# A kernel of eight layers on 8 cores: two heads in the two halves of the rows, products of zeros while TensorE waits, and single waits for the first weights

## The edit

1. Latent attention: QH, QL, KH and KL hold the two heads of a pair in the two halves of the rows, without zeros. A matmul contracts over the 64 rows of one head, and the matmuls of a pair's two heads alternate and write two banks. The negated maxima are added by one matmul for each head over 512 columns (`sel` by `nm`). ScalarE writes high parts with one instruction for a tile instead of two (three for k), VectorE the low part of q with one instead of two, and GpSimd no longer clears QH and QL.
2. `keep_running(bank, n)` puts n matmuls of a BF16 tile of zeros (128x128 by 128x256) ahead of waits of TensorE. There are 370 of them in the program: 68 in the first attention, 34, 39 and 34 in the three mixtures, 78 in the latent attention, 20 in the scan, 26 in the window attention and 71 in the FP4 MLP.
3. The first block: `a0_w` is loaded by ScalarE's queue, the loads have semaphores of their own, VectorE splits the weights, and the latents start with the high parts.

```diff
         nc.all_engine_barrier()
         self.group_sems = []
 
+    def keep_running(self, bank, n):
+
+        for _ in range(n):
+            self.nc.tensor.matmul(bank[:, 0:T], self.still[:, 0:P], self.still[:], start=True, stop=True)
+
 
 
         nc, I = self.nc, self.ins
-        xt_loaded, x_high = self.semaphore("xt_loaded"), self.semaphore("x_high")
-        self.x_loaded, self.x_low = self.semaphore("x_loaded"), self.semaphore("x_low")
+        xt_loaded, self.still_set = self.semaphore("xt_loaded"), self.semaphore("still_set")
+        self.ident_loaded, self.x_loaded = self.semaphore("ident_loaded"), self.semaphore("x_loaded")
+        self.x_high, self.x_low = self.semaphore("x_high"), self.semaphore("x_low")
         xt_in = self.X[:].rearrange("p n d -> p (n d)")
 
         def sync(sp):
             sp.dma_start(xt_in, I["xt"]).then_inc(xt_loaded, 16)
             first.sync(sp)
-            sp.dma_start(self.idF[:], I["ident"]).then_inc(self.x_loaded, 16)
+            sp.dma_start(self.idF[:], I["ident"]).then_inc(self.ident_loaded, 16)
             sp.dma_start(self.id2[:], I["ident2"]).then_inc(self.x_loaded, 16)
             sp.wait_ge(self.x_low, 1)
             sp.dma_start(self.X[:], I["x"].rearrange("(n p) d -> p n d", p=P)).then_inc(self.x_loaded, 16)
 
         def gpsimd(pool):
+            pool.memset(self.still[:], 0.0).then_inc(self.still_set, 1)
             pool.memset(self.mhalf[:], -0.5)
             first.gpsimd(pool)
 
         def scalar(act):
+            first.scalar(act, 0)
             act.wait_ge(xt_loaded, 16)
-            act.activation(self.XH[:], xt_in, ACT.Copy).then_inc(x_high, 1)
-            first.scalar(act)
+            act.activation(self.XH[:], xt_in, ACT.Copy).then_inc(self.x_high, 1)
+            first.scalar(act, 1)
 
         def vector(dve):
-            dve.wait_ge(x_high, 1)
+            first.vector(dve, 0)
+            dve.wait_ge(self.x_high, 1)
             dve.tensor_tensor(self.XL[:], xt_in, self.XH[:].bitcast(F32), ALU.subtract).then_inc(self.x_low, 1)
-            first.vector(dve)
+            first.vector(dve, 1)
 
         return Engines(sync, gpsimd, scalar, first.tensor, vector)
         uh, ul = sb("uh", [DL, NU], F32R), sb("ul", [DL, NU], F32R)
         wout, bout, one_row = sb("wout", [P, D]), sb("bout", [1, KC * D]), sb("one_row", [1, P])
         vec, cs = sb("vec", [P, 6]), sb("cs", [P, 2 * T])
-        w_loaded, loaded, split, w_low = sem("weights_loaded"), sem("constants_loaded"), sem("weights_split"), sem("weights_low")
+        w_loaded, up_loaded, tables_loaded, loaded = (sem("weights_loaded"), sem("raising_loaded"), sem("tables_loaded"),
+                                                      sem("constants_loaded"))
+        w_high, w_low, up_high, up_low = sem("weights_high"), sem("weights_low"), sem("raising_high"), sem("raising_low")
 
         def setup_sync(sp):
-            for dst, src in ((w_in, "a0_w"), (up_in, "a0_up")):
-                sp.dma_start(dst[:], I[src]).then_inc(w_loaded, 16)
-            rest = ((wout, "a0_wout"), (bout, "a0_bout"), (vec, "a0_vec"), (cs, "a0_cs"), (one_row, "one_row"))
-            for dst, src in rest:
+            sp.dma_start(up_in[:], I["a0_up"]).then_inc(up_loaded, 16)
+            for dst, src in ((vec, "a0_vec"), (cs, "a0_cs")):
+                sp.dma_start(dst[:], I[src]).then_inc(tables_loaded, 16)
+            for dst, src in ((wout, "a0_wout"), (bout, "a0_bout"), (one_row, "one_row")):
                 sp.dma_start(dst[:], I[src]).then_inc(loaded, 16)
 
-        LOADED = 16 * 5
-
-        def setup_scalar(act):
-            act.wait_ge(w_loaded, 32)
-            act.activation(wh[:], w_in[:], ACT.Copy)
-            act.activation(uh[:], up_in[:], ACT.Copy).then_inc(split, 1)
-
-        def setup_vector(dve):
-            dve.wait_ge(split, 1)
-            dve.tensor_tensor(wl[:], w_in[:], wh[:].bitcast(F32), ALU.subtract)
-            dve.tensor_tensor(ul[:], up_in[:], uh[:].bitcast(F32), ALU.subtract).then_inc(w_low, 1)
+        TABLES, LOADED = 16 * 2, 16 * 3
+
+        def setup_scalar(act, part):
+            if part == 0:
+                act.dma_start(w_in[:], I["a0_w"]).then_inc(w_loaded, 16)
+            else:
+                act.wait_ge(up_loaded, 16)
+                act.activation(uh[:], up_in[:], ACT.Copy).then_inc(up_high, 1)
+
+        def setup_vector(dve, part):
+            if part == 0:
+                dve.wait_ge(w_loaded, 16)
+                dve.tensor_copy(wh[:], w_in[:]).then_inc(w_high, 1)
+                dve.wait_ge(w_high, 1)
+                dve.tensor_tensor(wl[:], w_in[:], wh[:].bitcast(F32), ALU.subtract).then_inc(w_low, 1)
+            else:
+                dve.wait_ge(up_high, 1)
+                dve.tensor_tensor(ul[:], up_in[:], uh[:].bitcast(F32), ALU.subtract).then_inc(up_low, 1)
 
         setup = Engines(setup_sync, idle, setup_scalar, idle, setup_vector)
 
...
                     act.activation(lat_h[s][:], bB[s][0:DL, 0:T], ACT.Identity, bias=vec[0:DL, 2:3]).then_inc(lat_half[s], 1)
@@ -392,14 +411,24 @@
             def tensor(pe, ahead):
                 load.tensor(pe)
                 ahead(pe)
-                pe.wait_ge(self.x_low, 1)
-                pe.wait_ge(w_low, 1)
+                pe.wait_ge(self.still_set, 1)
+                self.keep_running(ps[7], 20)
 
                 def x_parts(s):
                     return self.XH[:, s * T:(s + 1) * T], self.XL[:, s * T:(s + 1) * T]
 
-                def latent(s):
-                    mm3(nc, bB[s][0:DL, 0:T], wh[:, 2 * D:NW], wl[:, 2 * D:NW], *x_parts(s)).then_inc(lat_ps[s], 1)
+                def latents():
+                    down_h, down_l = wh[:, 2 * D:NW], wl[:, 2 * D:NW]
+                    pe.wait_ge(self.x_high, 1)
+                    pe.wait_ge(w_high, 1)
+                    for s in range(S):
+                        nc.tensor.matmul(bB[s][0:DL, 0:T], down_h, x_parts(s)[0], start=True, stop=False)
+                    pe.wait_ge(w_low, 1)
+                    for s in range(S):
+                        nc.tensor.matmul(bB[s][0:DL, 0:T], down_l, x_parts(s)[0], start=False, stop=False)
+                    pe.wait_ge(self.x_low, 1)
+                    for s in range(S):
+                        nc.tensor.matmul(bB[s][0:DL, 0:T], down_h, x_parts(s)[1], start=False, stop=True).then_inc(lat_ps[s], 1)
 
                 def queries(s):
                     mm3(nc, bA[s][:, 0:T], wh[:, 0:D], wl[:, 0:D], *x_parts(s))
...
                                              start=False, stop=(t == KC - 1))
                     m.then_inc(tail[s].y_ps, 1)
 
-                for s in range(S):
-                    latent(s)
+                latents()
                 queries(0)
+                pe.wait_ge(up_low, 1)
                 keys(0)
                 queries(1)
                 keys(1)
-                pe.wait_ge(self.x_loaded, 48)
-                pe.wait_ge(loaded, LOADED)
+                pe.wait_ge(self.ident_loaded, 16)
                 turn_tokens(0)
                 turn_tokens(1)
                 for s in range(S):
                     raised(s, 2, bB[s][:, T:2 * T]).then_inc(v_ps[s], 1)
+                self.keep_running(vtok_bank, 12)
                 sum_scores(0)
                 for s in range(S):
                     turn_values(s)
@@ -482,15 +516,18 @@
                 blend(0)
                 project(0)
                 blend(2)
+                self.keep_running(bA[0], 14)
                 tail[0].pe(pe)
                 project(1)
+                self.keep_running(bA[0], 16)
                 tail[1].pe(pe)
+                self.keep_running(bA[0], 6)
 
             def vector(dve, ahead):
                 load.vector(dve)
                 v = nc.vector
                 link = Chain(dve, dchain)
-                dve.wait_ge(loaded, LOADED)
+                dve.wait_ge(tables_loaded, TABLES)
                 cos, sin = cs[:, 0:T], cs[:, T:2 * T]
                 for s in range(S):
...
@@ -858,6 +894,8 @@
                     m.then_inc(v_ps, 1)
 
                 def gates_turned():
+                    if not rms:
+                        self.keep_running(ps[bR if router == "mlp" else bG], 16 if router == "mlp" else 10)
                     pe.wait_ge(g_done, 1)
                     for t in range(NTILE):
                         m = nc.tensor.transpose(ps[bR][0:2 * GK, t * P:(t + 1) * P], G[:, t, :, :].rearrange("p u k -> p (u k)"),
@@ -900,10 +938,12 @@
                 else:
                     route()
                 if rms:
+                    self.keep_running(ps[bO[1]], 5)
                     pe.wait_ge(rn_done, 1)
                     for t in range(NTILE):
                         m = nc.tensor.transpose(ps[bG][:, t * P:(t + 1) * P], xn[:, t, :], self.idF[:])
                     m.then_inc(rnt_ps, 1)
+                    self.keep_running(ps[bO[1]], 10)
                 for k in range(NU + LAG):
                     if k < NU:
```

(141 more changed lines are left out.)

## What the kernel has to compute

```python
x = x_in                                          # [16, 256, 128]
h = layernorm(x) * ln_scale + ln_bias
c_q, c_kv = h @ w_down_q.T, h @ w_down_kv.T       # 64 wide each
q = rope((c_q @ w_up_q.T).reshape(b, s, 16, 64))  # 16 heads of 64
k = rope((c_kv @ w_up_k.T).reshape(b, s, 16, 64))
v = (c_kv @ w_up_v.T).reshape(b, s, 16, 64)
attn = softmax(q @ k.T / 8)                       # per head, 256 x 256
out = (attn @ v) @ w_out.T + x
```

## Baseline

| | before |
|---|---|
| median of 3 runs | 551.03 us (551.01 to 556.12) |
| the profiled execution's own time | 554.34 us |
| its span on the slowest core (core 1) | 552.6 us |
| spans of the 8 cores | 546.1 to 552.6 us |
| mean granted TensorE clock, 8 cores | 0.854 to 0.882 |
| busy PE / DVE / ACT / POOL | 427.8 / 419.8 / 272.1 / 215.6 us |
| latent attention, pairs of heads | about 125 to 228 us of the span |

### Profiler output for the unedited kernel

How to read it: one execution, slowest core, us unless ns; L and a number is a source line. 1 busy time by engine, 2 the same in 40 slices (tenths; PEclk the granted TensorE clock), 3 DMA queues, 4 the chain that set the end, 5 groups by cost and what they waited for, 6 DMA issues and landing times. The chain is left out here.

```text
span 552.6 us, 6156 instructions; the slowest of 8 cores (546.1 to 552.6 us)
## 1 busy us (share of the span) xinstructions
PE 427.8 (77%) x1908; PEld 312.1 (56%) x1908; DVE 419.8 (76%) x790; ACT 272.1 (49%) x477; POOL 215.6 (39%) x198
## 2 busy tenths in 40 slices
PE   5977779356999999679999656987588797756733
PEld 4755556245889999657777412322266574544423
DVE  3896488676887773387888679999669999765694
ACT  2440646228777775267776276555056654230420
POOL 1872115434343430414564135677303563221121
PEclk9996589768999999869999865999979988975665
DMA  6730200210000000115220310000032210000000
GB/s 158 206 114 1 76 2 0 82 38 1 1 0 2 2 1 20 38 41 152 95 69 1 106 29 1 1 1 0 0 120 76 64 38 0 0 2 0 0 0 19
DMA packets 10872, 21.49 MB, mean 39 GB/s; under 512 B 3060, under 2 KB 5592, under 8 KB 10776
## 3 DMA queue, kind: packets, MB, share of 16 engines
q1 hardware_dynamic: 10520, 19.27, 11.2%
q0 software_dynamic: 320, 1.84, 1.5%
HBM read 20.83 MB, written 0.26 MB: 38 GB/s over the span
## 5 line engine op out<-in xcount | busy, mean ns | idle before, releaser
L1058 DVE TENSOR_TENSOR f_hl<-bank,f_hh 128x512 fp32r<-128x512 f32 x92 | 63.2, 689 | 3.6 <-ACT f_hh L811 1.1
L756 POOL TENSOR_TENSOR f_w_l<-f_w_in,f_w_h 128x1024 fp32r<-128x1024 f32 (+1 forms) x19 | 41.5, 2183 | 50.4 <-ACT f_w_h L782 50.4
L1049 DVE CAST f_hh<-bank 128x512 fp32r<-128x512 f32 x69 | 47.4, 687 | 8.4 <-PE bank L62 4.0
L769 POOL TENSOR_TENSOR f_acc<-f_acc,f_tmp 128x512 f32<-128x512 f32 x20 | 25.8, 1290 | 68.4 <-DVE f_tmp L1010 68.4
L1666 POOL TENSOR_TENSOR m_hc<-m_h,m_cs 128x512 f32<-128x512 f32 x32 | 40.6, 1271 | 23.8 <-DVE m_h L1822 23.8
L60 PE MATMUL bank<-f_hh,f_w_h 128*128 128x512 f32 x92 | 41.7, 454 | 8.2 <-DVE f_hl L1058 8.2
L802 ACT ACTIVATE bank<-bank 128x512 f32<-128x512 f32 x52 | 30.4, 584 | 31.8 <-PE bank L62 31.6
L1748 PE MATMUL bank<-m_hc,idF 128*128 128x512 f32 x64 | 38.5, 698 | 8.5 <-POOL m_hc L1666 8.2
L1245 POOL TENSOR_TENSOR a_up_in<-a_up_in 128x256 f32<-128x256 f32 x32 | 23.0, 731 | 55.3 <-DVE a_up_in L1527 55.2
L1822 DVE TENSOR_TENSOR_SCAN m_h<-bank,m_dbu 128x512 f32<-128x512 f32 x32 | 38.7, 1212 | 0.0
L62 PE MATMUL bank<-f_hl,f_w_h 128*128 128x512 f32 x92 | 37.2, 405 | 0.0
(11 more groups left out here) (374 smaller groups left out, 1214.5 us busy)
## 6 DMA issues: line engine op xcount, KB each, us to landing
f_w_in<-in_f_w SPq DMA_DIRECT2D x19, 512.0 KB, 4.2
a_up_in<-in_a_up SPq DMA_DIRECT2D x5, 512.0 KB, 7.9
f_w_in<-in_f_w SPq DMA_DIRECT2D x8, 256.0 KB, 6.2
m_sel<-in_m_sel POOLq DMA_DIRECT2D x1, 1024.0 KB, 8.5
f_sel<-in_f_sel POOLq DMA_DIRECT2D x3, 256.0 KB, 6.4
f_w_in<-in_f_w SPq DMA_DIRECT2D x1, 576.0 KB, 4.0
a_cs<-in_a_cs SPq DMA_DIRECT2D x2, 256.0 KB
a_wout<-in_a_wout SPq DMA_DIRECT2D x1, 512.0 KB
```

What stands on the lines that cost most here:

```text
L756: pool.tensor_tensor(w_l[:, e % WR, :], w_in[:, e % RAW, :], w_h[:, e % WR, :].bitcast(F32), ALU.subtract).then_inc(w_low, 1)
L769: pool.tensor_tensor(acc[:], acc[:], tmp[:, r % 2, :], ALU.add).then_inc(acc_done, 1)
L1049: v.tensor_copy(hh[:, k % HR, :], hidden).then_inc(h_high, 1)
L1058: v.tensor_tensor(hl[:, k % HR, :], hidden, hh[:, k % HR, :].bitcast(F32), ALU.subtract).then_inc(h_split, 1)
```

## Measured

Change in run time: -3.2%.

| | before | changed |
|---|---|---|
| median, first comparison | 553.46 us | 535.56 us |
| ratio to before, 95% interval | | 0.9679 (0.9638 to 0.9719) |
| ratio on another chip | | 0.9703 (0.9653 to 0.9753), 535.91 us |
| spans of the 8 cores in the profile | 546.1 to 552.6 us | 530.6 to 533.6 us |
| mean granted clock of the cores | 0.854 to 0.882 | 0.906 to 0.921 |

The kernel is 3.2% faster, some 17 to 18 us. The page of the changed kernel (slowest core 6): the span, the busy times, and the granted clock in 40 slices.

What follows compares the result with a forecast made beforehand. TensorE was taken to bound the latent attention. 551 - 7.5 (latent attention) - 5 - 5 (clock) - 1.5 (first weights) = 532 us, 80% between 521 and 545 us.

Steps and rivals of the forecast that it cites:

- TensorE bounds the latent attention, and two row halves work at once: Latent attention: TensorE sets the pace, busy 11.86 of 12 us; halves working at the same time save 11.5 us.
- That this nets 7.5 us: Latent attention: overlapping score matmuls save 11.5 us, the selecting matmuls give back 3.8 us, net about 7.5 us.
- The relief of ScalarE and VectorE is off the path: Latent attention: less ScalarE and VectorE work only lets TensorE's gain through; no size of its own.
- The clock, 10 us in two terms of 5: Zeros raise the clock: 5 us where TensorE is nearly always busy, 5 us in work behind long waits.
- The first term: Stretches with TensorE nearly always busy below full clock: zeros save what the clock cost, 3 and 2 us.
- The dummies fit in the waits: Ahead of the latent attention: 44 dummies at 0.12 to 0.24 us, 5 to 11 us, against 12.4 us of wait.
- The first weights, 1.5 us: First block: the 6.8 us wait for the first weights shrinks by an estimated 1.5 us.
- the other way: Latent attention halves don't overlap (+7.7 us); zeros raise no clock, ending late by 11 us: 568 us; slower over 1%: 0.05.

Runs made afterwards that it cites:

- 544.9: The changed kernel without its 370 products of zeros: 544.9 us, ratio 0.9829 to the kernel before.
- 544.54 us: The kernel before with the latent attention's part of the change alone, no zeros, old first-block loads: 544.54 us, ratio 0.9836.
- 589.31 us: The kernel before with the latent attention's part alone, all score matmuls of head 0 ahead of head 1, no zeros: 589.31 us, ratio 1.0641.

## Afterwards

### Why the prediction was right, and which of its terms were not

The prediction was 532 us (521 to 545) from 551 us; the change measured 535.56 and 535.91 us, ratios 0.968 and 0.970 to the kernel before. **The main cause has two parts of nearly equal size.** The latent attention's new layout, alone in the kernel before, gives a ratio of 0.984, about 9 us. Taking the 370 products of zeros out of the changed kernel gives a ratio of 0.983 instead of 0.968 to 0.970, so they are worth 7 to 8 us. The first block's loads add nothing that the times show.

- *TensorE bounds the latent attention, and two row halves work at once* was right. Pairs of score matmuls start at the same hundredth of a us, where each started 0.12 us after the last. With the same matmuls one head after the other, the block takes 124.1 us instead of 118.7 us (no zeros in either).
- *That this nets 7.5 us* was too high. From the start of the first maximum to the end of the last normalisation the loop took 100.2 us before and 96.0 us with the new layout alone, 4.3 us less (medians of 8 cores). The sum took half of the slots away, 6 of 12 in a pair; in the median 8 remained, so 16 x 2 x 0.12 = 3.8 us less came of it. It also left out the change between matmuls of 128 and of 64 rows, 0.21 us where equal ones take 0.12 us, twice in each of 16 pairs: an estimate of 2.8 us. The Trainium skill, page "TensorEngine Tiling (Array Packing)", section "Key Properties", states that a change of tiling mode drains TensorE; that sentence was quoted beside the forecast and no price for it put into the sum. This trace agrees, at 0.087 us a change. Together these are more than the 3.2 us that are missing, so the loop gained some 3 us by another way that the sum did not have.
- *The relief of ScalarE and VectorE is off the path* was not tested by itself. It does not carry the loop: with all of the relief and one head's matmuls after the other's the loop took about 101.0 us, no less than the 100.2 us before. But TensorE's longer waits there, for the maxima above all, may be shorter for it, and the 3 us may lie there; this stays open.
- *GpSimd's part* the forecast did not look at. The old layout needed QH and QL cleared, and GpSimd's two clears (5.30 us) stood beside VectorE's norm, which took 5.82 us instead of 1.12 us. The 12.4 us that TensorE waited there was read as a place for zeros and not asked why it was so long. With two clears of 4.39 us put back into the changed kernel the norm takes 4.96 us and the kernel 538.62 instead of 535.91 us. So the new layout's gain was near in size, but half of it comes from the clears: 4.7 us in the norm, 4.3 us in the loop.
- *The clock, 10 us in two terms of 5* was right in kind and somewhat too high: 7 to 8 us. It comes on all cores: over four executions each, the mean span of a core fell from 539.0 us without zeros to 532 us with them, and the slowest core of an execution from 542.6 to 534 us. The first term stood for two mixtures, 3 and 2 us; in one profile of each kernel they gained 1.6 and 1.9 us. Blocks vary by as much from core to core, so the places of the rest were not settled.
- *The dummies fit in the waits* was wrong in one place. The 44 ahead of the latent attention were measured against 12.4 us of wait, and the same change shortened it. The norm is done 4.9 us into the block, and TensorE turns its result at 5.9 us on four cores and at 7.6 us on the four where the zeros ran partly at half clock. With the clears put back, part of the longer norm hid behind them: the norm grew by 3.84 us, the kernel by 2.7 us.
- *The first weights, 1.5 us* held at the place and not at the end. The first rope instruction of VectorE starts at 8.1 us instead of 9.9 us (medians of the cores, no zeros in either), yet 544.9 and 544.54 us are the same time, with the head attention at 56.1 and 56.4 us. That block varies by some 5 us from core to core with the clock, so where the 1.8 us go was not settled.

The good total is in part luck. The loop was put 3 us too high, the zeros 2 to 3 us and the first weights 1.5 us; 4.7 us of clears were left out, and the opposite signs hide most of it. The 568 us named as the other way needed row halves that don't overlap and zeros that don't raise the clock; neither held.

### What to carry to other kernels

Before filling a long wait, ask what makes it long: here a clear on GpSimd beside a norm on VectorE cost 4.7 us, while the 52 zeros put around it brought the first maximum of the loop forward by 0.8 us on four cores and back by 0.9 us on the other four. Matmuls over 64 rows pay when the two halves alternate and when few steps lead in and out of them; collect them in one stretch for each loop step, and check on all cores that the clock stays up. Count dummy work anew whenever the wait ahead of it gets shorter, at half clock too, and judge it by the spans of all cores over several executions: one profile can mislead.

### What the runs showed of the hardware that I had not expected

- **A busy TensorE can stay at half clock.** With one head's half-row matmuls after the other's and no zeros, core 6 was at 0.50 (1.2 GHz) for 99 us, most of it busy 12.00 of 12 us, and core 1 for 75 us, while six cores did the same loop at 1.00 (2.4 GHz). With zeros one core did so for 89 us. On both the clock was at 1.00 when the loop began and fell to 0.50 within 3 us, after more than 10 us at 0.50 shortly before it; but the same holds for core 0, which recovered. The Trainium skill, page "TensorE: Matmul & The Clock Gate", section "Part 1: The HAM clock gate", has the clock go up with sustained matmul activity; here the measurement decides, as busy time in the profile did not tell whether the clock would rise. What sets it apart was not tried; the one difference between the kernels of 544.54 us and 589.31 us is the order of the matmuls. Times of this kind came in 5 of 5 executions in that order without zeros and in 2 of 6 with them, and in none of the 16 with alternating heads, but for the kernel with the clears put back: one of its four took 561.88 us, with four cores of one die at a mean clock of 0.79 to 0.81, and no trace of it.
- **A third clock, 0.81.** In the kernel with zeros and one head after the other, two of eight cores had a granted clock of 0.81 for about 80 us in a mixture and 54 us in the scan behind it, with 44 matmuls in 12 us where a core at 1.00 had 50. Their block took 85.7 us instead of 78. Both are of one die, and the die's other two cores were at 1.00. The other profiles hold only 0.50 and 1.00.
- **Zeros count.** Products of a BF16 tile of zeros kept the clock at 1.00 in a stretch that had 0.50 without them, both with 8.5 us busy of 12, and the same 29 matmuls took 6.35 us instead of 10.6 us.
- **A clear on GpSimd stops float32 `tensor_scalar` work on VectorE almost wholly.** Of four instructions of 1.12 us in sum the first two end 0.08 and 0.15 us after the second clear, whether the clears take 4.39 or 5.30 us, and the other two take their usual 0.33 us each.
- **Changing between matmuls of 128 and 64 rows costs 0.087 us**, the same in both directions.
